# First stage of a fused two-layer transformer kernel: load queue, order of the norms, early deviations

## The edit

The load queue of ScalarE is given up: the texts, the rows of the second norm and the position table are issued by SyncE, behind the five patch tiles and the projection weights, and ahead of the class token and the attention constants. A first square root of a constant is put at the head of ScalarE's list. VectorE normalises all five patch tiles before the first text statistics. The product with the second norm's gain becomes a step of its own (`scale_by_gain`), placed ahead of the step that adds the position (`place`), which waits for the position offset of its own tile and no longer for all five. The lists of TensorE, ScalarE and VectorE are reordered so that a deviation is taken some steps of VectorE before its result is used, and the numbering of the transposition units (`TEXT_UNIT`, `IMAGE_UNIT`) follows the new order.

```diff
@@ -27,8 +27,8 @@
 IMAGE_ROWS = [min(128, B * NPATCH - 128 * j) for j in range(NI)]
 IMAGE_ALL = IMAGE_ROWS[:-1] + [64 + B]
 NG = 4
-TEXT_UNIT = (0, 1, 2, 4, 6, 8, 10, 11)
-IMAGE_UNIT = (3, 5, 7, 9, 12)
+TEXT_UNIT = (0, 1, 3, 4, 6, 7, 9, 10)
+IMAGE_UNIT = (2, 5, 8, 11, 12)
 GROUPS = (range(0, 5), range(5, 11), range(11, 16), range(16, 22))
 NORM_GROUPS = (range(0, 5), range(5, 11), range(11, 16), range(16, 19), range(19, 22))
 DK = D // 128
@@ -98,7 +98,7 @@
         std1, std2, std0, r1, r2, r0 = (sb(n, [128, NI]) for n in ("std1", "std2", "std0", "rstd1", "rstd2", "rstd0"))
         stt, mvt = sb("stats_text", [128, B, 6]), sb("mean_var_text", [128, B, 2])
         stdt, rt, shift = (sb(n, [128, B]) for n in ("std_text", "rstd_text", "shift_text"))
-        eps = sb("eps_tok", [128, 1])
+        eps, warm = sb("eps_tok", [128, 1]), sb("sqrt_eps", [128, 1])
 
         patch_in, text_in = [sem(f"patch_in_{j}") for j in range(NI)], [sem(f"text_in_{g}") for g in range(NG)]
         small_in, w_in, rows_in, cls_in = (sem(n + "_in") for n in ("tok_small", "tok_w", "tok_rows", "cls"))
@@ -133,6 +133,13 @@
                 patches(2)
                 patches(3)
                 patches(4)
+                for g in range(NG):
+                    sp.dma_start(text[:, g * per:(g + 1) * per], d["txt"][g * per:(g + 1) * per].rearrange("b p d -> p b d"))\
+                      .then_inc(text_in[g], 16)
+                    if g == 0:
+                        sp.dma_start(rows[:, 0, :], d["ln2_g"].to_broadcast([128, D])).then_inc(rows_in, 16)
+                        sp.dma_start(rows[:, 1, :], d["ln2_b"].to_broadcast([128, D])).then_inc(rows_in, 16)
+                        sp.dma_start(pos[:], d["pos"]).then_inc(rows_in, 16)
                 sp.dma_start(cls[64:64 + B, :], d["cls_pos"].to_broadcast([B, D])).then_inc(cls_in, 16)
                 sp.dma_start(tok[64:64 + B, NI - 1, :], d["cls"].to_broadcast([B, D])).then_inc(cls_in, 16)
                 for dst, src in m.attn_loads:
@@ -193,28 +200,28 @@
                 pe.wait_ge(small_in, 48)
                 pe.wait_ge(constants_set, 2)
                 turn_patches(0)
+                turn_patches(1)
                 pe.wait_ge(w_in, 16)
                 project(0)
-                turn_patches(1)
                 turn_patches(2)
                 project(1)
+                turn_patches(3)
+                project(2)
+                turn_patches(4)
+                project(3)
                 turn_text(0)
                 turn_text(1)
-                turn_patches(3)
-                project(2)
+                project(4)
+                turn_image(0)
                 turn_text(2)
-                turn_image(0)
-                turn_patches(4)
-                project(3)
                 turn_text(3)
                 turn_image(1)
-                project(4)
                 turn_text(4)
+                turn_text(5)
                 turn_image(2)
-                turn_text(5)
-                turn_image(3)
                 turn_text(6)
                 turn_text(7)
+                turn_image(3)
                 turn_image(4)
 
             @block.gpsimd
@@ -241,14 +248,6 @@
 
             @block.scalar
             def _(act):
-                for g in range(NG):
-                    act.dma_start(text[:, g * per:(g + 1) * per], d["txt"][g * per:(g + 1) * per].rearrange("b p d -> p b d"))\
-                       .then_inc(text_in[g], 16)
-                    if g == 0:
-                        act.dma_start(rows[:, 0, :], d["ln2_g"].to_broadcast([128, D])).then_inc(rows_in, 16)
-                        act.dma_start(rows[:, 1, :], d["ln2_b"].to_broadcast([128, D])).then_inc(rows_in, 16)
-                        act.dma_start(pos[:], d["pos"]).then_inc(rows_in, 16)
-
                 def patch_deviation(j):
                     n = IMAGE_ROWS[j]
                     act.wait_ge(mv1_done, j + 1)
@@ -309,51 +308,52 @@
                        .then_inc(unit_kept, 1)
 
                 act.wait_ge(constants_set, 2)
+                act.activation(warm[:], eps[:], ACT.Sqrt)
                 patch_deviation(0)
+                patch_deviation(1)
                 act.wait_ge(small_in, 48)
-                patch_deviation(1)
                 gain(0)
                 patch_deviation(2)
                 gain(1)
-                text_deviation(0)
+                patch_deviation(3)
                 gain(2)
                 token_deviation(0)
+                patch_deviation(4)
+                gain(3)
+                text_deviation(0)
+                token_deviation(1)
                 text_scale(0)
                 text_scale(1)
-                patch_deviation(3)
+                image_deviation(0)
+                gain(4)
                 keep_text(0)
                 keep_text(1)
                 text_deviation(1)
-                image_deviation(0)
-                gain(3)
+                token_deviation(2)
                 text_scale(2)
-                token_deviation(1)
-                keep_text(2)
-                patch_deviation(4)
                 keep_image(0)
                 image_deviation(1)
                 text_scale(3)
-                gain(4)
-                token_deviation(2)
+                keep_text(2)
                 keep_text(3)
                 text_deviation(2)
+                token_deviation(3)
+                text_scale(4)
                 keep_image(1)
                 image_deviation(2)
-                text_scale(4)
+                text_scale(5)
                 keep_text(4)
-                text_scale(5)
+                keep_text(5)
                 text_deviation(3)
-                token_deviation(3)
+                token_deviation(4)
+                text_scale(6)
                 keep_image(2)
                 image_deviation(3)
-                keep_text(5)
-                text_scale(6)
-                token_deviation(4)
-                keep_image(3)
                 text_scale(7)
-                image_deviation(4)
                 keep_text(6)
                 keep_text(7)
+                image_deviation(4)
+                keep_image(3)
                 keep_image(4)
 
             @block.vector
@@ -401,11 +401,15 @@
                     dve.wait_ge(st2_done, j + 1)
                     dve.bn_aggr(mv2[0:n, j, :], st2[0:n, j, :]).then_inc(mv2_done, 1)
 
-                def place(j):
-                    n, every = IMAGE_ROWS[j], IMAGE_ALL[j]
+                def scale_by_gain(j):
+                    n = IMAGE_ROWS[j]
                     dve.wait_ge(mv2_done, j + 1)
                     dve.scalar_tensor_tensor(tok[0:n, j, :], ps[0:n, YB + j % 2, 0:D], mv2[0:n, j, 0:1], rows[0:n, 0, :],
                                              ALU.subtract, ALU.mult).then_inc(scaled, 1)
+
+                def place(j):
+                    n, every = IMAGE_ROWS[j], IMAGE_ALL[j]
+                    dve.wait_ge(pos_done, j + 1)
                     dve.wait_ge(std2_done, j + 1)
                     dve.reciprocal(r2[0:n, j:j + 1], std2[0:n, j:j + 1]).then_inc(r2_done, 1)
                     dve.wait_ge(r2_done, j + 1)
@@ -433,32 +437,36 @@
                 patch_norm(1)
                 patch_statistics(2)
                 patch_norm(2)
+                patch_statistics(3)
+                token_statistics(0)
+                patch_norm(3)
+                patch_statistics(4)
+                dve.wait_ge(rows_in, 48)
+                scale_by_gain(0)
+                patch_norm(4)
                 text_statistics(0)
+                place(0)
+                token_statistics(1)
+                scale_by_gain(1)
                 text_invert(0)
-                token_statistics(0)
-                patch_statistics(3)
-                patch_norm(3)
-                dve.wait_ge(rows_in, 48)
-                dve.wait_ge(pos_done, NI)
-                place(0)
                 text_statistics(1)
-                text_invert(1)
-                token_statistics(1)
                 image_norm(0)
-                patch_statistics(4)
-                patch_norm(4)
                 place(1)
                 token_statistics(2)
+                scale_by_gain(2)
+                text_invert(1)
+                text_statistics(2)
                 image_norm(1)
-                text_statistics(2)
+                place(2)
+                token_statistics(3)
+                scale_by_gain(3)
                 text_invert(2)
-                place(2)
                 text_statistics(3)
-                text_invert(3)
                 image_norm(2)
-                token_statistics(3)
                 place(3)
                 token_statistics(4)
+                scale_by_gain(4)
+                text_invert(3)
                 image_norm(3)
                 dve.wait_ge(cls_done, 1)
                 place(4)
```

## The program it belongs to

```python
def tokens(img, cls_token, cls_pos, ln1_g, ln1_b, W, bias, ln2_g, ln2_b):
    # img (16, 3, 96, 96) -> 16 x 36 patches of 768 numbers
    x = patches(img)
    x = layernorm(x, ln1_g, ln1_b)                 # over 768
    x = einsum('bhwp,pd->bhwd', x, W) + bias       # 768 -> 256
    x = layernorm(x, ln2_g, ln2_b)                 # over 256
    x = x.reshape(16, 36, 256) + posemb_sincos_2d
    return concatenate((cls_token + cls_pos, x), axis=1)

h = concatenate([tokens(x, ...), txt], axis=1)     # (16, 165, 256)
h = h + attention0(_layernorm(h), ...)
h = h + experts0(_layernorm(h), ...)
h = h + attention1(_layernorm(h), ...)
h = h + experts1(_layernorm(h), ...)
```

## Where the time went without the edit

| | |
|---|---|
| time, median of 3 runs | 1065.75 us (1064.78 to 1065.8) |
| profiled execution, its own time | 1067.13 us |
| its span | 1065.4 us |
| mean granted TensorE clock | 0.86 |
| busy share TensorE / weight load / VectorE / ScalarE / GpSimd | 84% / 71% / 64% / 54% / 23% |
| packets of the SyncE queue (q1), of the ScalarE queue (q10) | 81.83 MB, 3.02 MB |

### One profiled run, no edit

The page is one execution under the profiler, slowest core; times in us unless marked ns, Lnnn a source line. Parts: engine busy times, 40 slices in busy tenths (PEclk is TensorE's granted clock), DMA queues, the critical chain, the costliest instruction groups (busy, mean ns, idle before and its releaser), DMA issues. The chain is left out here.

```text
span 1065.4 us, 19058 instructions
## 1 busy us (share of the span) xinstructions
PE 893.7 (84%) x6216; PEld 759.9 (71%) x6217; DVE 683.4 (64%) x1614; ACT 579.2 (54%) x1483; POOL 242.7 (23%) x242
## 2 busy tenths in 40 slices
PE   3769999999997935999999937989791269999995
PEld 3458888888886824888888825756591249999885
DVE  3667888888886654677677624465337836766672
ACT  2548988988985713655656525311150246555661
POOL 1201011011010010333333310064002044454422
PEclk9859999999998957999999976955555569999998
DMA  9169000000000643656556453300071035455521
GB/s 306 68 129 298 1 0 0 0 0 0 0 1 15 174 104 143 187 160 196 174 173 195 106 111 96 113 0 1 11 199 45 0 108 152 119 124 124 124 24 20
DMA packets 71635, 101.26 MB, mean 95 GB/s; under 512 B 12839, under 2 KB 59032, under 8 KB 71288
## 3 DMA queue, kind: packets, MB, share of 16 engines
q1 hardware_dynamic: 57528, 81.83, 25.3%
q0 software_dynamic: 11520, 15.88, 8.5%
q10 hardware_dynamic: 2544, 3.02, 1.0%
HBM read 81.07 MB, written 21.87 MB: 97 GB/s over the span
## 5 line engine op out<-in xcount | busy, mean ns | idle before, releaser
L909 ACT ACTIVATE probs<-psum,neg_max 128x165 f32<-128x165 f32 x384 | 139.7, 485 | 24.2 <-DVE neg_max L812 23.5
L812 DVE TENSOR_REDUCE neg_max<-psum 128x3 f32<-128x495 f32 x128 | 85.5, 669 | 43.4 <-PE psum L699 41.7
L1491 PE MATMUL psum<-w,e_hT 128*128 x448 | 101.4, 380 | 1.1 <-ACT e_hT L1528 1.1
L1528 ACT ACTIVATE e_hT<-psum,b1T 128x128 f32<-128x128 f32 x224 | 60.8, 383 | 68.8 <-PE psum L1481 68.7
L2206 PE MATMUL psum<-e_xT,e_w_parts 128*128 128x512 f32 x384 | 92.5, 400 | 2.1 <-DVE e_xT L2273 2.1
L2219 PE MATMUL psum<-e_w_parts,e_hT_high 128*128 128x256 f32 x512 | 94.0, 284 | 0.0
L1491 PEld LDWEIGHTS psum<-w,e_hT 128*128 128x128 f32 x448 | 83.2, 190 | 11.4 <-issue 1.3
L1473 PE MATMUL psum<-w_split,e_xT 128*128 128x512 f32 x336 | 86.1, 406 | 6.0 <-DVE e_xT L1556 3.6
L2244 ACT ACTIVATE e_h<-psum,e_b1T 128x512 f32<-128x512 f32 x64 | 44.1, 688 | 81.3 <-PE psum L2206 73.9
L2206 PEld LDWEIGHTS psum<-e_xT,e_w_parts 128*128 128x128 f32 x384 | 72.7, 191 | 19.6 <-issue 2.5
L2219 PEld LDWEIGHTS psum<-e_w_parts,e_hT_high 128*128 128x128 f32 x512 | 80.4, 192 | 0.0
(11 more groups left out here) (299 smaller groups left out, 1998.2 us busy)
## 6 DMA issues: line engine op xcount, KB each, us to landing
w_raw<-in_w SPq DMA_DIRECT2D x28, 1024.0 KB, 5.0
expert_w<-in_w SPq DMA_DIRECT2D x16, 1024.0 KB, 7.8
w<-in_w SPq DMA_DIRECT2D x8, 1024.0 KB, 12.7
h<-h SPq DMA_DIRECT2D x6, 720.0 KB, 8.6
h<-h SPq DMA_DIRECT2D x6, 600.0 KB, 6.3
normed_rows<-xn SPq DMA_DIRECT2D x4, 720.0 KB, 6.4
out<-h SPq DMA_DIRECT2D x1, 2640.0 KB, 15.6
normed_rows<-xn SPq DMA_DIRECT2D x4, 600.0 KB, 7.9
```

Of the source, the lines that this page charges most:

```text
L812: dve.tensor_reduce(nmax[:, u % 4, :], ps[:, ST + u % 4, 0:3 * SEQ] .rearrange("p (s t) -> p s t", s=3), AX.X, ALU.max, negate=True)\
L909: x = act.activation(p[:, u % 4, :, s], ps[:, ST + u % 4, s * SEQ:(s + 1) * SEQ], ACT.Exp, bias=nmax[:, u % 4, s:s + 1])
L1491: last = pe.matmul(ps[:, YB + n, 0:D], hT[:, c, :], w2f[:, bass.ds(e * (FK * D) + c * D, D)], start=(c == 0), stop=(c == FK - 1))
L1528: last = act.activation(hT[:, f * 4 + c, :], ps[:, TB + f, c * 128:(c + 1) * 128], ACT.Gelu, bias=b1T[:, bass.ds(e * FK + f * 4 + c, 1)])
```

## A guess before measuring

Loads were taken to set the pace up to about 22 us, then ordered lists waiting for one another; 8 us from the earlier first tile plus about 2 us from the remaining chain gave 10 us, so 1055.5 us, range 1051 to 1061.

## Measured

The kernel now needs 1.4% less time.

| | before | changed |
|---|---|---|
| time, median of 4 runs | 1065.78 us (1064.78 to 1065.91) | 1053.46 us (1041.22 to 1055.33) |
| ratio, with 95% interval | | 0.986 (0.9814 to 0.9906) |
| profiled execution, its own time | 1067.13 us | 1052.56 us |
| first matmul of the next stage | 63.94 us | 51.15 us |
| span behind it | 1001.5 us | 999.6 us |

The kernel is faster. In the two profiled executions 12.79 us of the 14.57 us lie in the first stage and 1.8 us behind it. The changed kernel's four runs spread by 14 us and those of before by 1 us; the last experiment shows where two executions of the changed kernel differ by such an amount.

What follows compares the result with a forecast made beforehand.

Steps and rivals of the forecast that it cites:

- nothing from the later stages: Behind the first stage: later stages only start sooner, so nearly all of the 10 us is on the path.
- the loads: First stage: class rows behind 5.6 MB of loads at 340 GB/s land near 21 us, first placed tile near 23 us.
- the first 8 us: First stage, up to the first placed tile: 8 us expected from the earlier first tile.
- the size of the rest: First-stage chain behind the first tile: about 2 us expected, of the 10.5 us of VectorE's text waits.
- The strongest way to the other side: Loads: one queue moves only 170 GB/s, class rows land near 36 us, kernel about 1071 us; chance of slower 0.04.

Runs made afterwards that it cites:

- the last experiment: The changed kernel run again with no edit, against the kernel before: ratio 0.9813, six runs with median 1043.63 us beside 1067.07 us.

## Looking back

### Why the prediction was right in sign and wrong in its sum

The prediction was 1055.5 us, a gain of about 10 us: 8 us because the first placed token tile comes earlier, 2 us because VectorE waits less for text deviations behind it, and nothing from the later stages. Measured were 1053.46 us by the median, and by the ratio 0.986, which gives 1050.9 us of the 1065.78 us before, just below its range of 1051 to 1061 us. In the profiled executions the gain was 14.57 us: 8.65 us in the first term, 4.14 us in the second and 1.8 us in the third. In what follows the first placement is the step that adds the position to the first token tile.

**Main cause.** Most of the gain is made in the first stage: the next stage's first matmul moves from 63.94 to 51.15 us, 12.79 us earlier, and in a second profile of the same kernel to 52.64 us, 11.30 us earlier. The first placement comes 8.65 us earlier (31.88 to 23.23 us); by themselves the loads bring 4.37 us of this and the reordered lists 4.02 us. The stretch behind it is 4.14 us shorter, and there the lists count: with the lists alone it shrank by 2.07 us, with the loads alone it grew by 3.44 us. From the full change, putting the loads back costs 6.70 us, inverting the text deviations directly behind their statistics 10.59 us, and moving the patch norms of the last two tiles back behind the first text 8.99 us. These three costs add up to 26.28 us, twice the gain, so the parts lean on each other. A part of each cost is TensorE's clock: the last projection took 4.46 to 4.49 us in these three runs and 2.80 us in the changed kernel. Counted from the second profile, where it took 4.14 us, the costs add up to 21.81 us against a gain of 11.30 us.

**Right: the loads.** One queue was expected to deliver the class rows where two had, near 21 us, and with them the position offsets that hold the first placement. GpSimd took them at 21.46 us (21.48 us before), with 318 GB/s from 10 to 20 us against 340 GB/s, and the first placement came at 23.23 us, near the 23 us forecast, after a wait of 1.5 us for its offset. The Trainium skill (DMA: Bandwidth & Descriptors, Issuing engines are not separate DMA queues) says that transfers started from several engines run on the same 16 DMA engines and interleave; the trace agrees, in that giving up a queue did not delay the class rows, while the third patch tile was read at 9.38 us in place of 17.90 us.

**Right in size, not as a head start of the loads: the first 8 us.** The prediction let the loads set the pace and did not say which lists its first term needs; it also set the forecast 23 us beside the old gain product at 31.30 us, not beside the old placement at 31.88 us. Loads alone brought the first placement only to 27.51 us, as under the old lists it waits for all five position offsets (3.4 us of VectorE's time). Nor did that head start reach the end, as the sum has it: 3.44 of the 4.37 us were lost behind it, about 2.6 us of them while TensorE projected at a lower clock than before (5.49 and 4.49 us for the last two projections against 4.41 and 2.80 us). Whether the old lists bring that clock is open.

**Wrong: the size of the rest.** The stretch behind the first placement was to shrink by 2 us and shrank by 4.14 us; in the second profile, with its slower last projection, by 2.49 us. The reading that text deviations hold VectorE was right in kind: 10.5 us in four waits before, none listed after. But the wait is a link of a ring, not a cost to be taken off one engine. With each inversion put back directly behind its statistics, TensorE waited 4.17 us for VectorE's gain product, ScalarE 4.73 us for a transposition behind that projection, and VectorE 7.09 us for the deviation behind that copy. The early patch norms help in another way: with the last two tiles put back, ScalarE waited 6.43 us and TensorE 4.54 us for VectorE's patch work, and the time from the first to the second placement rose from 6.03 to 13.40 us, part of it at a lower clock.

**Wrong: nothing from the later stages.** This step took the ratio out of the range: three of the four runs lie inside it (1052.56 to 1055.33 us), and the fourth took 1041.22 us, with a mean granted clock of 0.876 beside their 0.860 to 0.864. Behind the first stage the profiled execution took 999.6 us against 1001.5 us before, with a mean granted clock of 0.64 against 0.51 in the first 20 us of the next stage; that this alone makes the 1.8 us is not shown. Another execution of the unaltered changed kernel took 986.2 us there, since the second layer's attention got a clock of 0.95 in place of 0.50 for 24 us. The ten single runs of the changed kernel lie between 1039.86 and 1055.33 us. So 11.3 to 12.8 us of the stage are shown, and the large differences beyond them go with the granted clock. Whether the change makes the higher clock likelier is open: none of the 40 runs of the kernel before was under 1057.6 us, but two of ten runs with the loads alone took 1050.26 and 1053.94 us, though its stage gained only 0.93 us. No run altered only the phase in which the later stages start.

**The strongest way to the other side** was one queue moving half as much, 170 GB/s. It moved 318 GB/s, so that did not occur.

### What to carry to other kernels

Where several engines with ordered lists hand small results to each other, look for the ring: an engine that asks for a result and stands waiting for it, while the producer stands behind work that needs the waiting engine. Leaving out the steps between request and use cost 10.59 us here, up to 1.7 us of it through a lower clock. The earlier loads were worth 6.70 us behind the new lists and 0.93 us under the old ones, and in either figure TensorE's clock has a part. So compare the granted clock of a stage before you explain what two runs of it differ by, don't price the parts of such a reordering by adding them up, and don't carry a head start to the end of a stage without asking which wait behind it will absorb it.

### What the runs showed of the hardware that was not expected

The same kernel, unaltered, took 1040.57 and 1052.56 us in two profiled executions, and six runs of it on one chip spread from 1039.86 to 1055.09 us. Of the 12.0 us between the two profiles, the first stage accounts for 1.49 us in the other direction, and a stretch of 24 us in the second layer's attention for most of the rest: TensorE was busy 22.31 and 23.82 us in it, at mean granted clocks of 0.95 (mostly at the level of 2.4 GHz) and 0.50 (that of 1.2 GHz), and one line's matmul took 351 and 547 ns. From 692 to 699 us TensorE was busy all the time at 0.50 in both, and the clock rose in one alone; a TensorE that the profile shows busy 23.82 of 24 us stayed at 0.50 in the other. The Trainium skill (TensorE: Matmul & The Clock Gate, What's actually happening) says that the number of slow-clock matmuls at the start of one kernel varies from run to run; the trace shows such a variation in the middle of one, 84 matmuls against 128 in 24 us.
